# Reordering the prefix of an eight-core gated-linear-attention kernel: key weights, casts, sums and product banks

## What was changed

- Loads: key-weight tiles 2 and 3 are issued ahead of the second chunk of tokens.
- TensorE: the first key product, of chunk 0 and the first half of the columns, is taken out of the loop and put ahead of the transposes of chunk 1; `gate2(0, 1)` and the first `suffix` products move ahead of these too.
- VectorE: the second cast and the first `k_decay` move ahead of chunk 1's norm and of chunk 2's statistics.
- ScalarE: in the loop, the cast (n = 1, 2) or the weight sum (n = 3 to 7) moves from the end of an iteration to the place behind the two `gate_ln`, ahead of the two `decay`. `x_rstd(3)` moves ahead of the decays of iteration 0, and `x_rstd(1)` behind those of chunk 0.
- Banks: the second-half key product of chunk 6 goes to PSUM bank 0 in place of bank 1, so that the last products alternate between the two banks; the waits follow.

```diff
--- before.py
+++ after.py
@@ -740,6 +740,9 @@
 
         return 7 - n % 8
 
+    def kp_bank(n, half):
+        return 0 if (n, half) == (6, 1) else half
+
     def dec_of(n, half):
 
         return dec[2 + n % 4 if half else n % 2]
@@ -810,10 +813,12 @@
             if n == 0:
                 t.wait_ge(s_wk[0], 2 * half + 2)
                 t.wait_ge(s_wk[1], 2 * half + 2)
-            if n >= 1:
-                t.wait_ge(s_kpe[half], n)
+            if (n, half) == (6, 1):
+                t.wait_ge(s_kpe[0], 8)
+            elif n >= 1:
+                t.wait_ge(s_kpe[half], n - (n == 7 and half))
             for j in range(16):
-                mm = t.matmul(out=ps[half][:, 0:512], lhsT=xT[:, j, c * 128:(c + 1) * 128],
+                mm = t.matmul(out=ps[kp_bank(n, half)][:, 0:512], lhsT=xT[:, j, c * 128:(c + 1) * 128],
                               rhs=wk_t[:, j, half * 512:(half + 1) * 512], start=(j == 0),
                               stop=(j == 15))
             mm.then_inc(s_kp[half], 1)
@@ -825,17 +830,19 @@
         t.wait_ge(s_set, 1)
         t.wait_ge(s_kc, 5)
         gate2(0, 0)
-        x_transposes(1)
-        gate1(1)
         gate2(0, 1)
         suffix(0, 0)
         suffix(0, 1)
+        k_prefix(0, 0)
+        x_transposes(1)
+        gate1(1)
         for n in range(8):
             if n:
                 x_transposes(n + 2)
             if n < 7:
                 gate2(n + 1, 0)
-            k_prefix(n, 0)
+            if n:
+                k_prefix(n, 0)
             if n < 7:
                 suffix_rest(n, 0)
                 suffix_rest(n, 1)
@@ -852,7 +859,7 @@
             k_prefix(n, 1)
 
 
-        t.wait_ge(s_kpe[0], 8)
+        t.wait_ge(s_kpe[1], 7)
         t.wait_ge(s_dec, 16)
         for q in range(32):
             half, j = q // 16, q % 16
@@ -1248,7 +1255,7 @@
             w, c = 2 * n + half, x_chunk(n)
             v.wait_ge(s_kp[half], n + 1)
             v.wait_ge(s_dec, w + 1)
-            v.tensor_tensor(out=kp[:, c, half * 512:(half + 1) * 512], in0=ps[half][:, 0:512],
+            v.tensor_tensor(out=kp[:, c, half * 512:(half + 1) * 512], in0=ps[kp_bank(n, half)][:, 0:512],
                             in1=dec_of(n, half)[:], op=OP.mult).then_inc(s_kpe[half], 1)
 
         sums = iter([j for j in SUMS if j.eng == "v"])
@@ -1263,15 +1270,15 @@
         x_norm(0)
         cast_wk(v.tensor_copy, v, 0)
         t1_copy(0)
+        cast_wk(v.tensor_copy, v, 2)
         x_stats(1)
         x_norm(1)
-        cast_wk(v.tensor_copy, v, 2)
-        t1_copy(1)
-        x_stats(2)
         for n in range(8):
             if n == 0:
+                k_decay(0, 0)
+                x_stats(2)
+                t1_copy(1)
                 x_norm(2)
-                k_decay(0, 0)
                 x_stats(3)
                 t1_copy(2)
                 x_norm(3)
@@ -1875,14 +1882,14 @@
         x_rstd(0)
         x_transposed(0)
         cast_wk(cast, s, 1)
-        x_rstd(1)
         gate_ln(0, 0)
-        x_transposed(1)
         gate_ln(0, 1)
         cast_wk(cast, s, 3)
-        x_rstd(2)
         decay(0, 0)
         decay(0, 1)
+        x_rstd(1)
+        x_transposed(1)
+        x_rstd(2)
         for n in range(8):
             if n:
                 x_transposed(n + 2)
@@ -1891,16 +1898,15 @@
                 gate_ln(n + 1, 1)
             if n == 0:
                 x_transposed(2)
+                x_rstd(3)
+            elif n < 3:
+                cast_wk(cast, s, 3 + 2 * n)
+            else:
+                sum_some(1)
             if n < 7:
                 decay(n + 1, 0)
                 decay(n + 1, 1)
-            if n == 0:
-                x_rstd(3)
             x_rstd(n + 4)
-            if 1 <= n < 3:
-                cast_wk(cast, s, 3 + 2 * n)
-            elif n >= 3:
-                sum_some(1)
 
         for q in range(32):
             half, j = q // 16, q % 16
@@ -2278,11 +2284,9 @@
         load_x(0)
         y.dma_start(out=k_f[:], in_=c_k).then_inc(s_kf, 16)
         y.dma_start(out=wkg2_f[:], in_=wkg2).then_inc(s_kg, 16)
-        load_wk(0)
-        load_wk(1)
+        for i in range(4):
+            load_wk(i)
         load_x(1)
-        load_wk(2)
-        load_wk(3)
         y.dma_start(out=cf_t[:], in_=c_f).then_inc(s_cf, 16)
         load_x(2)
         load_wk(4)
```

## The computation

```python
def _layernorm(x, axis=-1, eps=1e-5): ...

# attention: chunked gated linear attention, D=2048, H=8, chunks of 128 tokens
q = x @ Wq
k = x @ Wk * scaling
gk = jax.nn.log_sigmoid(x @ Wkg1 @ Wkg2 + bkg2) / NORM_GK
v = x @ Wv
g = x @ Wg + bg
# S_t = exp(gk_t)[:,None] * S_{t-1} + k_t^T v_t;  o_t = q_t S_t, chunk by chunk
o = _chunked_gla(split(q, dk), split(k, dk), split(v, dv), split(gk, dk))
o = (o - mu) / jnp.sqrt(var + EPS)
attn = (jax.nn.silu(g) * o) @ Wo

# feed-forward, each product on a Hadamard rotation, 8-bit activations, ternary weights
gate = h_bitlinear(hidden_states, w_gate)
up = h_bitlinear(hidden_states, w_up)
ffn = h_bitlinear(jax.nn.silu(gate) * up, w_down)

x = x + _layernorm(attn(_layernorm(x)))      # x: (4, 2048, 2048) f32
x = x + _layernorm(ffn(_layernorm(x)))
```

## Baseline

| what | value |
|---|---|
| time before, median of 3 runs | 2209.26 us (2208.75 to 2210.97) |
| profiled execution, its own time | 2210.1 us |
| span of the profiled core (core 4, the slowest) | 2208.6 us |
| TensorE (PE) busy | 2081.0 us, 94% of the span |
| VectorE (DVE) busy | 1294.9 us, 59% |
| ScalarE (ACT) busy | 1202.8 us, 54% |
| PE busy in 40 to 50 us, and in 100 to 120 us | 4.60 of 10 us, and 16.84 of 20 us |
| PE busy in 120 to 140 us, and in 140 to 180 us | 15.82 of 20 us, and 40.00 of 40 us |
| granted TensorE clock in 40 to 70 us | 0.80 to 0.86; 1.00 in the windows from 70 to 280 us |

### Profiler output for the unedited kernel

The page is one execution under the profiler, slowest core; times in us unless marked ns, Lnnn a source line. Parts: engine busy times, 40 slices in busy tenths (PEclk is TensorE's granted clock), DMA queues, the critical chain, the costliest instruction groups (busy, mean ns, idle before and its releaser), DMA issues.

```text
span 2208.6 us, 30482 instructions; the slowest of 8 cores (2198.6 to 2208.6 us)
## 1 busy us (share of the span) xinstructions
PE 2081.0 (94%) x10264; PEld 972.6 (44%) x10264; DVE 1294.9 (59%) x1838; ACT 1202.8 (54%) x1308; POOL 91.3 (4%) x156
## 2 busy tenths in 40 slices
PE   4889999999889988999999999999998999999998
PEld 2444445555434443444444444444443444444443
DVE  4656053555635857554444668779977898584002
ACT  3643674443535577887776455554755676763000
POOL 1000000000000001000000000000001011110000
PEclk9999999999999999999999999999999999999999
DMA  8779699979967278899888889888967698884223
GB/s 283 229 216 284 195 237 261 228 203 198 222 152 208 79 247 287 300 341 334 305 302 296 293 309 326 305 312 280 329 221 248 226 326 281 281 300 134 77 77 115
DMA packets 95781, 543.69 MB, mean 246 GB/s; under 512 B 11341, under 2 KB 11597, under 8 KB 41358
## 3 DMA queue, kind: packets, MB, share of 16 engines
q1 hardware_dynamic: 62574, 441.23, 59.2%
q0 software_dynamic: 14768, 67.22, 13.4%
q10 hardware_dynamic: 18288, 33.30, 5.0%
HBM read 533.41 MB, written 41.94 MB: 261 GB/s over the span
## 4 chain that ended last, share of the span: by engine, by line
PE 78%; DVE 8%; issue 5%; DMA 5%; ACT 4%; DVEq 0%; ACTq 0%; SPq 0%; POOLq 0%
PE ps L1161 34%; PE ps L1169 19%; PE ps L925 4%; PE ps L946 4%; PE ps L1030 3%; PE ps L891 3%; PE ps L866 2%; PE ps L816 2%; PE ps L903 2%; PE ps L1090 1%; DMA wfb<-wut 1%; DMA wq_s<-wq 1%; PE ps L1103 1%; DMA xin<-x_pre 1%; ACT xT L1846 1%
## 5 line engine op out<-in xcount | busy, mean ns | idle before, releaser
L1161 PE MATMUL ps<-xq,tq 128*128 128x512 bf16 x4096 | 898.5, 381 | 2.0 <-DVE tq L1509 1.9
L1161 PEld LDWEIGHTS ps<-xq,tq 128*128 128x128 fp8e4 x4096 | 401.2, 98 | 490.3 <-issue 14.5
L2022 ACT ACTIVATE wfb<-wfb,is_col 128x2048 int8<-128x2048 f32 x192 | 382.8, 1997 | 131.0 <-DMA wfb<-wut 97.3
L1169 PE MATMUL ps<-tq,P 128*128 128x512 fp8e4 x1920 | 423.4, 381 | 3.9 <-DMA tq<-tern_d 3.7
L1823 ACT ACTIVATE wfb<-wfb 128x2048 f32<-128x2048 f32 x173 | 329.4, 1905 | 136.7 <-DMA wfb<-wdt 57.7
L1169 PEld LDWEIGHTS ps<-tq,P 128*128 128x128 bf16 x1920 | 188.0, 98 | 233.4 <-issue 9.4
L1509 DVE TENSOR_SCALAR tq<-wfb 128x2048 fp8e4<-128x2048 int8 x177 | 215.9, 1221 | 59.3 <-ACT wfb L2022 59.0
L1767 DVE TENSOR_TENSOR P<-ps,bc_g 128x512 f16<-128x512 f32 x128 | 88.0, 687 | 130.4 <-PE ps L1161 130.4
L2135 ACT ACTIVATE sig_scr<-P 128x512 f16<-128x512 f16 x128 | 78.5, 622 | 154.7 <-DVE P L1767 151.9
L1774 DVE SCALAR_TENSOR_TENSOR P<-ps,s,P 128x512 f16<-128x512 f32 x128 | 95.0, 748 | 94.0 <-PE ps L1161 93.6
L1030 PE MATMUL ps<-wo_s,P_T 128*128 128x512 bf16 x512 | 116.1, 387 | 3.5 <-DVE P_T L1352 2.1
(11 more groups left out here) (225 smaller groups left out, 2081.4 us busy)
## 6 DMA issues: line engine op xcount, KB each, us to landing
wfb<-wgt SPq DMA_DIRECT2D x128, 1024.0 KB, 8.9
wfb<-wut SPq DMA_DIRECT2D x128, 1024.0 KB, 9.9
wfb<-wdt SPq DMA_DIRECT2D x128, 1024.0 KB, 8.4
tq<-tern_d ACTq DMA_DIRECT2D x79, 256.0 KB, 2.9
tern_d<-tq POOLq DMA_DIRECT2D x49, 256.0 KB, 7.6
tern_gu<-tq POOLq DMA_DIRECT2D x48, 256.0 KB, 7.7
tq<-tern_gu ACTq DMA_DIRECT2D x48, 256.0 KB, 6.5
xin<-x_pre SPq DMA_DIRECT2D x8, 1024.0 KB, 8.5
```

Of the source, the lines that this page charges most:

```text
L1161: mm = t.matmul(out=ps[k % 4][:, 0:512], lhsT=tq[e.slot][:, j, :], rhs=xq[g][:, j, :], start=(j == 0), stop=(j == 15))
L1169: mm = t.matmul(out=ps[bank][:, 0:512], lhsT=XQ_DST[2 + g][k4][:, kk * 512 + tok * 128: kk * 512 + tok * 128 + 128], rhs=w[:, kk * 512:(kk ...
L2022: s.activation(out=w.bitcast(I8T)[:, 0:D], in_=w, func=AF.Copy, scale=is_col[:, m:m + 1]).then_inc(s_wsc, 1)
```

## Timing with the edit

The kernel now needs 0.6% less time.

| | before | after |
|---|---|---|
| time, median of 6 runs | 2209.15 us (2208.05 to 2210.97) | 2196.1 us (2193.9 to 2197.84) |
| ratio to before, 95% interval | 1 | 0.994 (0.9927 to 0.9953) |
| start of the state products behind the prefix, median of 8 cores | 143.1 us | 129.1 us |
| from there to the end of the span, mean of 8 cores | 2060.4 us | 2060.8 us |

What follows compares the result with a forecast made beforehand. The prediction took TensorE in the prefix to be bound by waiting for a ring through ScalarE. It summed 8 us (ScalarE's order), 2 us (banks) and 1.5 us (start) to 11.5 us: 2198 us, range 2191 to 2206.

Steps and rivals of the forecast that it cites:

- The ring through ScalarE: In the prefix loop: the weight sum moved into ScalarE's idle time brings the copy 1.90 us earlier; 8 us gained.
- Two banks at the end: At the prefix's end: three products wait 1.0 us each for their bank; two banks remove two waits, 2 us gained.
- The early key product: At the start: key product from 35.12 to about 26 us, chunk 1's statistics about 7 us later; 1.5 us gain kept.
- Nothing behind the prefix is tied to absolute time: Behind the prefix: weight loads wait for their buffers, so everything should shift along with the earlier start.
- The danger named: In the prefix: late chunk 1 cancels the reordering's saving and engines wait for weights; only 2 us left, 2208 us.

## Looking back

### Why the prediction was right

The main cause of the 13 us is the place of one ScalarE operation in each iteration. With nothing changed but ScalarE's order in the loop (the cast or the weight sum ahead of the decays, and the rstd of chunk 3 ahead of two decays) the kernel took 2192.6 us beside 2208.5 us, and the state products that follow the prefix started 13.5 us earlier; all parts together make 14.0 us there. The prediction was 2198 us, range 2191 to 2206; measured were 2196.1 us. Its direction and its main mechanism were right. That its number came out so close is in part luck: it counted 11.5 us, and an under-sized term (5.5 us too little for ScalarE's order) made up for one with the wrong sign (3.4 us too much for the start). Starts and stretches below are medians of the eight cores, from one profiled execution of each kernel.

- **The ring through ScalarE (a weight sum or cast that nobody waits for stood ahead of the copy on which TensorE's second gate product hangs): right, but under-sized (8 us forecast, 13.5 us measured at the prefix).** Steady iterations went from 11.96 to 10.20 us, 1.76 us each, a little more than the 1.61 us of TensorE's wait that the prediction read off. It had taken off 1 us because TensorE would have almost no slack to ScalarE left; that loss did not come: in the steady iterations the second gate product starts without a wait. Iterations 2 and 3 were held to 1.5 us each, because the chunk statistics were thought to bind them next; they gave 2.96 and 2.48 us. In all, iterations 2 to 7 gave 12.0 us, where six times 1.5 less 1 had been counted. And the rstd of chunk 3, moved ahead of two decays, was given no term of its own; it brought the key product of chunk 1 forward by 2.0 us (50.9 to 48.9 us). ScalarE works in program order, which is all that the move is about: an operation whose result nobody waits for had stood ahead of one on which TensorE hung. The Trainium skill, "PSUM — Partial Sum Buffer", section "Engine vs sequencer instructions", says that the queues of ScalarE and VectorE are strictly first in, first out; this trace agrees, with chunk 3's copy standing behind chunk 4's rstd for 6.83 us.
- **Two banks at the end, so that a product need not wait until VectorE has emptied the bank of the last: right (2 us forecast, 2.3 us measured).** Three products had waited 1.0 us each; one such wait is left, and the last three products run back to back in 10.52 us. From the key product of chunk 4's second half to the state products it took 17.33 us with ScalarE's new order alone, and 15.02 us with the two banks added to that. The Trainium skill, "Perfetto Trace Analysis", section "Matmuls", advises that independent groups should rotate through PSUM banks so that emptying one overlaps the next; the trace agrees.
- **The early key product (two key-weight tiles loaded ahead of chunk 1, and the first product ahead of chunk 1's transposes): wrong (1.5 us gained forecast, about 2 us lost).** The product did start at 26 us in place of 34. But its lead did not reach the later chunks: with the new start alone the state products started at 143.0 us beside 143.1 before. And with ScalarE's new order it cost time: with the start put back and the rest kept, the state products came 1.9 us earlier (127.2 us in place of 129.1). The prediction saw that chunk 1 would be 7 us later and that its transposes would stand behind the product; that later chunks would be delayed it named only as a way to no gain, and its sum had no term for it. Chunk 3 goes into chunk 1's buffer, so its load was issued at 32.45 us, where before, on the same core, it was at 25.45 us. The strip of DMA busy shares (each digit is the share in tenths, 9 is 90% or more), 0 to 52 us in 40 slices of 1.3 us, on core 2 after and then on core 2 before:

```profile
DMA  0199997999999999999999996038999999989999
```

```profile
DMA  0289899999999999999999999999999999997009
```

After, the DMA engines run dry from 31 to 35 us (about 3 us of them lost, from the digits 6, 0, 3 and 8), while the load of chunk 3 waits for its buffer; before, they are busy without a gap until 47 us. Two key tiles then stand ahead of chunk 4, which comes late: VectorE waits 0.8 to 3.9 us for it, by core, and iteration 1 takes 10.59 us in place of 8.5. On the four cores that wait 2.9 us or more the state products start at 130.1 to 131.5 us; on the four that wait 1.7 us or less, at 126.8 to 128.0 us, as on all cores with the start put back. With the two key tiles put behind chunk 4, iteration 1 took 8.47 us, but chunk 5 was late in its place (iteration 2: 12.79 us). So the wait for loads is shown as the cause; that the 3 us gap is the whole of it was not tested by itself. Without ScalarE's new order the new start cost nothing that the starts show; that the slower ring left the loads time is likely, as VectorE waited at most 1.8 us for chunk 4 there, but was not tested.
- **Nothing behind the prefix is tied to absolute time: right.** From the start of the state products to the end the cores took 2060.4 us on average before and 2060.8 after, so the 14 us came through to the end but for what the slowest core varies by.
- **The danger named, that the later chunk 1 delays the next chunks and denser loads make the sums wait for weights: small.** The first half is the 2 us above. Of the second, ScalarE waited once for weights of a sum, 0.7 to 1.8 us on six of the eight cores, in the last iteration.

### What to carry to other kernels

Look for an engine that is idle ahead of one operation and busy with filler just ahead of the one that others wait for; here, moving the filler into the idle time gained about the wait that the critical engine showed, in every steady iteration. An operation made early gains nothing unless its result is what the next chunk waits for, and its loads can cost: with double-buffered inputs (two buffers in turn), a chunk that lands late frees its buffer late, and the queue can run dry. Test the parts of a compound change by landmarks in the trace: the total times here could not tell the start's 2 us, the start of one line on eight cores could, read core by core: a median hid that half of the cores lost 3 us and half next to nothing.

### What the runs showed of the hardware

Part of the larger gain in iterations 2 and 3 came from TensorE's clock. Before, on core 4, the gate products of iteration 2 came after 2.91 us of idle, and the sixteen small ones took 1.88 us:

```profile
66.42 0.50 PE L790 MATMUL ps<-wkg_t,t1p 65*128 65x512 bf16 x1 [2.91 <-ACT gk L1857]
66.85 1.88 PE L781 MATMUL ps<-xT,wkg_t 128*16 128x128 bf16 x16
```

With only ScalarE's loop reordered the same products, on core 1, came after 1.14 us and took 1.06 us:

```profile
63.61 0.38 PE L790 MATMUL ps<-wkg_t,t1p 65*128 65x512 bf16 x1 [1.14 <-ACT gk L1857]
63.91 1.06 PE L781 MATMUL ps<-xT,wkg_t 128*16 128x128 bf16 x16
```

The granted clock of core 4 in the stretch 65 to 70 us was 0.66 before, part of it at the lower of the two levels (1.2 GHz); after that reordering it was 1.00 (2.4 GHz) from 60 to 70 us on cores 1 and 4. The wait became 1.77 us shorter between these two traces, and iteration 2 became 2.9 us shorter (11.37 to 8.48 us): a short wait taken away gave back more than its own length there. In iteration 3 one key product of sixteen matmuls took 4.1 to 5.5 us on seven of the eight cores before and 3.62 us on all of them after the reordering. Not every such idle time lowers the clock: the eighth core is core 4, where 2.76 us of idle came shortly ahead of that product, the granted clock was 1.00 from 75 to 86 us, and the product took 3.63 us.
